# The next group's entries, normalisation, logits and first layer at other places of the steps

## The edit

The pairs of the next group's entries are due in the middle of the sixth step (e = 5), in place of the end of the fifth; the additions of its rows and its statistics stand there, for both halves. Its deviation comes at the end of the sixth step on ScalarE, and `shift`, `normalise` and the first `y_T` in the seventh (e = 6), `y_T` of the second half at the end of the seventh. In the eighth step (e = 7, `turn`) the first layer of the next step stands behind the second layer's first half, and the logits ahead of it. The amount of work is the same.

```diff
@@ entry_plan
+            if e < DUE:
+                goal, left = (pairs_for(g + 1), DUE + 0.6 - e) if g + 1 < G else (done, 1)
+            else:
+                goal, left = (pairs_for(g + 2), EX + DUE + 0.6 - e) if g + 2 < G else (done, 1)
+            early = max(pairs_for(g + 1) - done, 0) if e == DUE and g + 1 < G else 0
+            for i in range(early):
+                places[i % 3].append(done + i)
+            done += early
+            n = math.ceil(max(goal - done, 0) / left * (0.4 if e == DUE else 1))
             for i in range(n):
-                places[PLACES[min(n, 5)][i % 5]].append(done + i)
+                places[(3, 4)[i % 2] if e == DUE else PLACES[min(n, 5)][i % 5]].append(done + i)
@@ ScalarE
-                if after and e == 6:
-                    y_high(g + 1, 0)
+                turn = after and e == EX - 1
+                if two and turn:
+                    y_high(g + 1, 1)
+                if turn:
+                    z2(x, 0)
                 if x + 1 < EX * G:
                     z1(x + 1, 0)
-                if after and e == 5:
-                    deviation(g + 1)
                 if x + 1 < EX * G:
                     z1(x + 1, 1)
                 if e == 1:
                     weights_T(g)
-                z2(x, 0)
-                if two and e == 6:
-                    y_high(g + 1, 1)
+                if after and e == 6:
+                    normalise(g + 1)
+                if not turn:
+                    z2(x, 0)
+                if after and e == 6:
+                    y_high(g + 1, 0)
+                z2(x, 1)
                 if after and e == 5:
-                    normalise(g + 1)
-                z2(x, 1)
-                if after and e == 7:
+                    deviation(g + 1)
+                if turn:
                     exps(g + 1)
@@ VectorE
-                if x + 1 < EX * G:
+                if x + 1 < EX * G and not turn:
                     lo1(x + 1, 0)
-                if after and e == 6:
-                    y_low(g + 1, 0)
-                if after and e == 7:
-                    maxima(g + 1)
+                if two and turn:
+                    y_low(g + 1, 1)
...
-                if x + 1 < EX * G:
+                if x + 1 < EX * G and not turn:
                     lo1(x + 1, 1)
-                if after and e == 5:
+                if after and e == 6:
                     shift(g + 1)
...
                     weigh(x - 1, 0)
+                if turn:
+                    lo2(x, 0)
+                    maxima(g + 1)
+                    lo1(x + 1, 0)
                 for p in plan[x][2]:
                     add_pair(p)
-                lo2(x, 0)
-                if two and e == DUE - 1:
-                    rows_add(g + 1, 0)
-                    statistics(g + 1, 0)
+                if turn:
+                    lo1(x + 1, 1)
+                else:
+                    lo2(x, 0)
+                if after and e == DUE:
+                    for half in range(nhalf(g + 1)):
+                        rows_add(g + 1, half)
+                        statistics(g + 1, half)
...
-                if two and e == 6:
-                    y_low(g + 1, 1)
+                if after and e == 6:
+                    y_low(g + 1, 0)
...
-                if after and e == DUE - 1:
-                    rows_add(g + 1, nhalf(g + 1) - 1)
-                    statistics(g + 1, nhalf(g + 1) - 1)
@@ TensorE
-                if x + 1 < EX * G:
+                if x + 1 < EX * G and not turn:
                     L1(x + 1, 0)
                 for p in plan[x][0]:
                     entries(p)
-                if x + 1 < EX * G:
+                if x + 1 < EX * G and not turn:
                     L1(x + 1, 1)
...
                     L3(x - 1, 0)
                 L2(x, 0)
+                if turn:
+                    logits(g + 1)
+                    L1(x + 1, 0)
                 for p in plan[x][2]:
                     entries(p)
-                if two and e == 6:
-                    y_T(g + 1, 1)
+                if after and e == 6:
+                    y_T(g + 1, 0)
                 if e == 2 and nhalf(g) == 2:
                     biases(g, 1)
+                if turn:
+                    L1(x + 1, 1)
                 L2(x, 1)
...
-                if after and e == 5:
-                    y_T(g + 1, 0)
-                if after and e == 6:
-                    logits(g + 1)
+                if two and e == 6:
+                    y_T(g + 1, 1)
```

More of the change, by code:

```diff
@@ L16 @@
 import itertools
+import math
 from contextlib import ExitStack
@@ L83, in entry_plan @@
         for e in range(EX):
-            goal, left = (pairs_for(g + 1), DUE - e) if e < DUE and g + 1 < G else \
-                (pairs_for(g + 2), EX + DUE - e) if e >= DUE and g + 2 < G else (done, 1)
-            n = -(-max(goal - done, 0) // left)
             places = [[] for _ in range(5)]
+            if e < DUE:
[7 more added lines that the diff above has]
+            n = math.ceil(max(goal - done, 0) / left * (0.4 if e == DUE else 1))
             for i in range(n):
-                places[PLACES[min(n, 5)][i % 5]].append(done + i)
+                places[(3, 4)[i % 2] if e == DUE else PLACES[min(n, 5)][i % 5]].append(done + i)
             done += n
@@ L96, in entry_plan @@
         if nhalf(g) == 2:
-            x = EX * (g - 1) + DUE - 1
-            assert sum(len(p) for step in plan[:x] for p in step) + PRO_PAIRS >= pairs_upto(FIRST[g] + 2)
+            x = EX * (g - 1) + DUE
+            assert sum(len(p) for step in plan[:x] for p in step) + sum(map(len, plan[x][:3])) + PRO_PAIRS >= pairs_for(g)
     assert nhalf(0) == 1 and done == NPAIR and len(flat) == NPAIR - PRO_PAIRS
```

## The program it belongs to

```python
# x: (6250, 256), src, dst: (100000,)
xn = layernorm(x)
agg = segment_sum(xn[dst], src, num_segments=6250)
x = x + ((agg + xn) @ gW1 + gb1) @ gW2 + gb2
y = layernorm(x)
w = softmax(mean(y[None], axis=0) @ Wr + br)          # (6250, 8)
h = relu(bn1(einsum('fd,edh->feh', y, W1) + b1))      # 8 experts
h = relu(bn2(einsum('feh,ehk->fek', h, W2) + b2))
out = x + einsum('fed,fe->fd', einsum('feh,ehd->fed', h, Wo) + bo, w)
```

## Baseline

| | before |
|---|---|
| median of 3 runs | 1599.44 us (1594.75 to 1601.54) |
| the profiled execution's own time | 1600.76 us |
| its span | 1598.9 us |
| TensorE busy | 1275.5 us (80%) |
| VectorE busy | 1197.6 us (75%) |
| ScalarE busy | 868.3 us (54%) |
| GpSimd busy | 803.2 us (50%) |
| ScalarE, high and low half of `z2`, one each | 698 and 669 ns |
| VectorE, one `lo2` | 589 ns |

### One profiled run, no edit

How to read it: one execution, slowest core, us unless ns; L and a number is a source line. 1 busy time by engine, 2 the same in 40 slices (tenths; PEclk the granted TensorE clock), 3 DMA queues, 4 the chain that set the end, 5 groups by cost and what they waited for, 6 DMA issues and landing times. The chain is left out here.

```text
span 1598.9 us, 25967 instructions
## 1 busy us (share of the span) xinstructions
PE 1275.5 (80%) x8205; PEld 838.8 (52%) x8205; DVE 1197.6 (75%) x3474; ACT 868.3 (54%) x1625; POOL 803.2 (50%) x864
## 2 busy tenths in 40 slices
PE   3868885657677777888879888888888999788898
PEld 3746562345555544455545454555455666465665
DVE  9998985565677666777777777778678887777765
ACT  7887341544455444545455544555445656455685
POOL 3000006666666666666666666666666556656300
PEclk9969897888899899999999999999999999999999
DMA  9301115433233332323323223232333323232200
GB/s 293 105 1 55 51 57 168 142 90 100 87 104 92 98 99 88 112 88 96 106 88 115 88 87 113 88 116 88 88 112 88 109 83 109 86 103 87 73 11 11
DMA packets 82235, 150.86 MB, mean 94 GB/s; under 512 B 16855, under 2 KB 55034, under 8 KB 82100
## 3 DMA queue, kind: packets, MB, share of 16 engines
q0 software_dynamic: 39840, 108.84, 23.3%
q1 hardware_dynamic: 42260, 40.36, 7.9%
HBM read 129.87 MB, written 19.27 MB: 93 GB/s over the span
## 5 line engine op out<-in xcount | busy, mean ns | idle before, releaser
L519 POOL DMA_INDIRECT gbuf<-xn_hilo,dsti x830 | 788.7, 950 | 671.9 <-issue 201.4
L712 ACT ACTIVATE h<-PB,bnt,bns 128x512 f16<-128x512 f32 (+3 forms) x240 | 167.6, 698 | 341.7 <-remote 194.7
L1521 PE MATMUL PA<-yT,wsplit 128*128 128x512 f16 (+3 forms) x1440 | 313.4, 356 | 11.0 <-issue 7.8
L1537 PE MATMUL PB<-h,wsplit 128*128 128x512 f16 (+3 forms) x1440 | 300.6, 347 | 2.0 <-issue 1.9
L701 ACT ACTIVATE h<-PA,bnt,bns 128x512 f16<-128x512 f32 (+3 forms) x240 | 167.5, 698 | 215.2 <-PE PA L1521 102.9
L1142 DVE TENSOR_TENSOR h<-PB,h 128x512 f16<-128x512 f32 (+3 forms) x240 | 140.4, 589 | 89.8 <-ACT PB L713 68.7
L1521 PEld LDWEIGHTS PA<-yT,wsplit 128*128 128x128 f16 x1440 | 140.9, 102 | 111.9 <-issue 28.5
L1537 PEld LDWEIGHTS PB<-h,wsplit 128*128 128x128 f16 x1440 | 140.8, 101 | 93.9 <-issue 9.1
L971 DVE TENSOR_SCALAR onehot<-iota_row,srel 128x128 f16<-128x128 f16 x830 | 177.5, 265 | 0.0
L1136 DVE TENSOR_TENSOR h<-PA,h 128x512 f16<-128x512 f32 (+3 forms) x240 | 139.9, 588 | 37.8 <-ACT PA L702 31.9
L1040 DVE TENSOR_TENSOR acc<-acc,PN 128x256 f32 x276 | 114.6, 415 | 64.0 <-remote 28.1
(11 more groups left out here) (244 smaller groups left out, 1858.3 us busy)
## 6 DMA issues: line engine op xcount, KB each, us to landing
gbuf<-xn_hilo,dsti POOLq DMA_INDIRECT x830
xt<-x_whole_bins SPq DMA_DIRECT2D x49, 128.0 KB
out<-xt SPq DMA_DIRECT2D x49, 128.0 KB
acc<-in_x SPq DMA_DIRECT2D x4, 1536.0 KB
x_whole_bins<-acc SPq DMA_DIRECT2D x4, 1536.0 KB, 11.9
xn_hilo<-xt SPq DMA_DIRECT2D x24, 256.0 KB, 2.1
h<-in_L_ffn_W SPq DMA_DIRECT2D x16, 256.0 KB
h<-in_L_ffn_Wo SPq DMA_DIRECT2D x8, 256.0 KB
```

The source lines that it names most:

```text
L519: pool.indirect_dma_start(gbuf[:, k % SLOTS, :], None, xn_dram, bass.IndirectOffsetOnAxis(dsti[:, k:k + 1], 0)).then_inc(gat[k % SLOTS], 16)
L712: nc.scalar.activation(h2[:, e % 2, 0, h, 0:w], PB[:, h, 0:w], ACT.Relu, bias=sh, scale=sc)
L1521: last = T_.matmul(PA[:, h, 0:w], wsp[0][:, e, k, wp, h * P:(h + 1) * P], yT[:, g % 2, yp, k, 0:w], start=n == 0, stop=n == 5)
L1537: last = T_.matmul(PB[:, h, 0:w], wsp[1][:, e, k, wp, h * P:(h + 1) * P], h1[:, e % 2, yp, k, 0:w], start=n == 0, stop=n == 5)
```

## Expected

No engine was taken as full (TensorE 80% busy, VectorE 75%); waits between in-order engines set the time. Gains of 17, 6 and 4 us less 10 us gave 17 us less: 1582 us, range 1560 to 1602 us.

## Measured

Change in run time: +1.3%.

The changed kernel takes 1622.61 us (median of 10 runs, 1610.6 to 1627.36); the kernel before, in ten runs beside it, takes 1599.58 us. The ratio is 1.0131, with a 95% interval of 1.0103 to 1.0159: slower by about 21 us by the ratio (23 us between the two medians).

What follows compares the result with a forecast made beforehand.

Steps and rivals of the forecast that it cites:

- the 2.07 us of normalisation ahead of an activation: Normalisation now ahead of a second-layer activation; counted with the first layer's lost cover at 0.7 us a turn, 10 us.
- The step that failed: Between last transposes and logits: about 3.5 us of other work fills TensorE's low-part wait, taking away 17 of 20.8 us.
- the stretch that the prediction started from: TensorE ends an entry pair at 725.87 us and stands until 729.50 for the low part of the next group's last transposes.
- The price of the lost cover: Eighth step's start: third layer loses the first layer's 2.6 us of cover; with normalisation's delay, 10 us over 14 turns.
- The prediction's way to the other side: Normalisation delays both second-layer activations; TensorE waits 2.5 us more ahead of the third layer each turn: 1607 us; slower, chance 0.16.
- The clock: TensorE's granted clock falls after standing still, costing 1.23 us at one turn; it should fall less, gaining 6 us.
- ScalarE's wait for the variances: A 2.91 us wait ahead of a first-layer activation moves to the end of a step, gaining perhaps 4 us in all.

## Review

### Why the prediction was wrong

The prediction was 1582 us and a gain; the kernel took 1622.61 us, by the ratio 1.31% more than before.

**Main cause.** The change has two parts, and each of them alone makes the kernel slower. The first is the order of the eighth step, where the next group's first layer now stands behind the first half of the second layer. With this order alone put into the kernel before, and everything else left, the time rises by 1.13% (0.86 to 1.39%), against 1.31% (1.03 to 1.59%) for the whole change. With only the logits moved into the middle of that step it rises by 0.13%, so it is the first layer's place and not the logits'. The second part is the later preparation of the next group (entries, statistics, normalisation and transposes half a step to a step later). With it, and with the first layer at the start of the eighth step as before (the logits stay in the middle), the time rises by 2.49% (2.20 to 2.78%). Together they cost 1.31% and not the sum.

What the order alone does: the next group's first activation starts 42.2 us after the fifth step's end in place of 34.6 us (39.6 us in the changed kernel), in means over six groups. ScalarE used to do these activations while TensorE did the second layer. Now it stands idle (10.42 us at a time in one step, where it had 4.75 and 3.25 us) and then does 10.6 us of work in one piece. The eighth step grows from 14.0 to 17.3 us.

**What the order is paid for.** In the changed kernel the order can't just be taken back: with the first layer at the start of the eighth step again, it took 1.0249 times the time before. Its preparation comes late there, the first normalisation 22.9 us after the fifth step's end in place of 12.0 us, and TensorE waits 30.6 us for the low part of the last transposes. The prediction counted nothing for that lateness but the 2.07 us of normalisation ahead of an activation. Putting the statistics later still, at the end of the sixth step, raised the ratio from 1.0131 to 1.0374, and putting the normalisation behind one activation pair raised it to 1.0395: this chain has no slack. Late inputs and a late first layer are two ways to the same loss. With the first layer late, it makes no difference that was measured whether the preparation is late as well.

**The step that failed** is that the work put between the last transposes and the logits would take away most of the 20.8 us of TensorE's waits for the low part of those transposes, and that this would be time won. The waits for the low part did fall, from 20.8 to 3.5 us. But TensorE's idle time as a whole rose by 9.2 us: ahead of entry pairs alone it rose from 93.3 to 132.1 us. And the low part was only behind what ended late. The rows of the kernel before in the stretch that the prediction started from, of ScalarE, VectorE and GpSimd:

```profile
727.52 0.78 ACT L712 ACTIVATE h<-PB,bnt,bns 128x512 f16<-128x512 f32 x1 [3.69 <-remote]
727.68 0.42 DVE L1040 TENSOR_TENSOR acc<-acc,PL 128x256 f32 x1 [2.27 <-remote]
727.82 0.95 POOL L519 DMA_INDIRECT gbuf<-xn_hilo,dsti  x1 [1.75 <-remote]
...
728.34 0.41 DVE L1040 TENSOR_TENSOR acc<-acc,PL 128x256 f32 x1
728.67 0.68 DVE L1095 TENSOR_TENSOR yT<-PT,yT 128x512 f16<-128x512 f32 x1
```

VectorE had itself stood for 2.27 us before an addition of entries that is ahead of the low part in its queue. Those additions also free the accumulator banks that the next entry pairs write. With the order alone TensorE stood at the same place for the bank, 3.02 us, until 0.1 us after such an addition ended; with the whole change it stood 5.71 us for a bank in the step before. Why the addition itself came so late stays open: the matmuls that it adds stand in the rows as ended at 723.84 us, 3.8 us ahead of it. Here the Trainium skill bears on it: "PSUM — Partial Sum Buffer", section "Engine vs sequencer instructions", says that the queues of ScalarE, VectorE and GpSimd are strict first in, first out. The trace agrees: the low part starts at 728.67 us, right as the second addition (728.34 us, 0.41 us long) ends, though its transposes had long been done.

**The price of the lost cover**, the first layer's matmuls that no longer stand ahead of the third layer, was named, 0.7 us at each group's eighth step, 10 us in all, and was mis-sized. The order alone costs 1.13%, 18 us, after all that it gave; the eighth step lost 3.4 us (17.32 - 13.95) in the six groups. The prediction's way to the other side had the right direction, but with 1607 us less than half of the loss, and the place was not borne out. It put the trouble at the normalisation, which would delay the second layer's activations and leave TensorE waiting ahead of the third layer. These waits fell from 68.4 to 45.7 us, and moving the normalisation behind an activation made the kernel slower by a further 2.6%.

**The clock.** The prediction counted 6 us back from fewer slow stretches. No gain shows: the mean granted clock was 0.941 in the profiled execution before and 0.930 in the one after. But over the changed kernel's executions it lies between 0.922 and 0.944, so the fall itself is not clear of the scatter. Rows at the lower level of 1.2 GHz come behind a pause: after the 5.71 us wait the granted clock was 0.50 from 816.9 to 820.5 us, where six matmuls took 2.77 us, and 0.98 from 821 to 829 us; six such matmuls took 1.46 us later. "TensorE: Matmul & The Clock Gate" of the Trainium skill, section "What's actually happening", says that "the default state is throttled, and activity releases the throttle"; the trace agrees. But giving the clock back does not give the time back. With the order alone and twelve extra matmuls in the gap at each eighth step, the mean clock was 0.940, beside 0.937 for the kernel before, and the kernel still 1.32% slower. What share the slow stretches have was not isolated, as the extra matmuls take time themselves.

**ScalarE's wait for the variances** was counted as 4 us. ScalarE's idle time ahead of the deviation, in us, times and longest, first before, then changed:

```profile
ACT sd L655 <- issue: 17.8, 9, 3.0
ACT sd L655 <- DVE mv L1081: 10.2, 5, 2.9
```

```profile
ACT sd L662 <- DVE mv L1092: 13.7, 9, 2.3
ACT sd L662 <- issue: 7.1, 4, 2.3
```

The part that the profile puts to the variances rose from 10.2 to 13.7 us, but the sum fell from 28.0 to 20.8 us. So this wait did get shorter, by more than was counted, and the kernel did not get faster by it.

**What stays open.** With the first layer put back to its old place in the changed kernel, the next group's first activation starts as early as before (34.5 us), and the loss stands in a group's first step (14.3 us in place of 11.2 us). Why it comes out there was not shown. Nor was it shown which piece of the later preparation costs, what the bank waits cost by themselves, and why the parts do not add.

### What to carry to other kernels

Before a consumer is moved away from a wait, look at what the producer's engine itself waited for, and at what stands ahead of the producer in its queue: here the same late addition held both the low part and the bank, and a wait of 3.63 us for the one became a wait of 3.02 us for the other. Where one engine's work is the cover for another engine's wait, moving it later also takes the third engine's input away; read the idle time of the engine behind it. And the prices of two moves that serve the same end are not to be summed (here 1.13% and 2.49% gave 1.31%): each has to be tried alone.

### What the runs showed of the hardware

In the kernel before, three engines' waits for TensorE ended within 0.3 us of each other, at 727.52, 727.68 and 727.82 us, while the matmuls that they wait for stand in the rows as ended at 725.9 us or earlier: the second half of the second layer begins at 721.95 us and takes 1.46 us, and ScalarE's activation of it starts at 727.52 us, 4.1 us later, after an idle time that the profile puts down to "remote". The waits of that name before the second layer's activation sum to 180.4 us in the changed kernel and to 194.7 us in the kernel before, so they did not grow with the change. But a pause of TensorE is not to be read from its own rows alone; here the start of the instruction that waits for it is the safer mark, and the step times go by it. What holds the releases back was not found.
